# Two transformer layers on one core: cross attention scores by masked keys, and first-layer outputs computed turned, with values stationary in column halves

**Profiler page.** One profiled execution on the slowest core, in us unless ns is written; L12 is line 12 of the kernel. 1 busy time (PEld: TensorE's weight loads), 2 busy tenths in 40 slices (PEclk: granted clock), 3 DMA queues, 4 the chain that ended last, 5 costly groups with the idle time before them and its releaser, 6 DMA issues.

```text
span 1978.2 us, 50059 instructions
## 1 busy us (share of the span) xinstructions
PE 1733.7 (88%) x14101; PEld 1421.2 (72%) x14102; DVE 1468.8 (74%) x4549; ACT 1248.9 (63%) x4727; POOL 962.6 (49%) x1754
## 2 busy tenths in 40 slices
PE   3999999999999487899999999999999998588890
PEld 2888888888888465777777777777777777456660
DVE  1667777777777525888898989988989888556665
ACT  2666666666666134888887878877878887322224
POOL 2224334343343324555665665665666553346664
PEclk9999999999999587999999999999999999689995
DMA  6200000000000114000000000000000000011114
GB/s 205 58 9 16 10 15 13 12 15 10 15 13 9 46 37 138 12 10 16 14 10 14 15 9 15 14 9 15 14 9 15 13 6 7 22 42 49 50 46 133
DMA packets 76595, 58.43 MB, mean 30 GB/s; under 512 B 20928, under 2 KB 68192, under 8 KB 76256
## 3 DMA queue, kind: packets, MB, share of 16 engines
q1 hardware_dynamic: 63728, 37.30, 6.8%
q0 software_dynamic: 8448, 17.35, 3.9%
q10 hardware_dynamic: 4336, 2.75, 0.5%
HBM read 35.83 MB, written 19.44 MB: 28 GB/s over the span
## 4 chain that ended last, share of the span: by engine, by line
PE 43%; DVE 9%; issue 4%; ACT 4%; POOL 1%; DVEq 1%; DMA 1%; ACTq 0%; SPq 0%; POOLq 0%
PE bank L1808 12%; PE bank L2034 8%; PE bank L2077 5%; PE bank L2109 4%; PE bank L2221 3%; PE bank L2233 3%; DVE probs L1480 3%; ACT probs L984 2%; PE bank L2091 2%; PE bank L2121 1%; PE bank L2055 1%; PE bank L1933 1%; DVE a_wp L1441 1%; DVE probs L1494 1%; PE bank L2092 0%
## 5 line engine op out<-in xcount | busy, mean ns | idle before, releaser
L984 ACT ACTIVATE probs<-probs,neg_top 128x130 f32<-128x130 f32 (+1 forms) x1024 | 397.4, 406 | 2.9 <-DVE neg_top L1488 2.1
L1808 PE MATMUL bank<-ident,probs 128*128 128x128 f32 x1624 | 247.0, 288 | 56.7 <-DVE null_pT L1123 23.8
L1808 PEld LDWEIGHTS bank<-ident,probs 128*128 128x128 f32 x1624 | 199.8, 150 | 104.5 <-issue 66.1
L984 ACT ACTIVATION_READ_ACCUMULATOR probs<-probs,neg_top 128x1 f32 x1024 | 209.1, 204 | 0.0
L1123 DVE COPY pT<-bank 128x512 f32<-128x512 f32 (+2 forms) x272 | 153.6, 565 | 63.2 <-PE bank L1808 60.6
L715 POOL TENSOR_TENSOR r_norm<-norm,minus_half 128x32 f32<-128x32 f32 x32 | 173.9, 5436 | 42.7 <-DVE norm L1435 42.7
L879 ACT ACTIVATE probs<-bank,neg_top 128x128 f32<-128x128 f32 x512 | 180.4, 383 | 0.0
L867 ACT ACTIVATE pT<-bank 128x512 f32<-128x512 f32 x192 | 114.4, 596 | 67.7 <-PE bank L1808 66.8
L2077 PEld LDWEIGHTS bank<-v,pT 128*128 128x128 f32 x1024 | 128.3, 197 | 35.3 <-issue 21.4
L1808 PEld LDWEIGHTS bank<-ident,o 128*128 128x128 f32 x832 | 98.8, 143 | 74.9 <-issue 47.3
L1808 PE MATMUL bank<-ident,o 128*128 128x128 f32 x832 | 135.3, 281 | 19.7 <-issue 15.1
(11 more groups left out here) (346 smaller groups left out, 4969.8 us busy)
## 6 DMA issues: line engine op xcount, KB each, us to landing
f_w<-in_L_ffn_W SPq DMA_DIRECT2D x32, 256.0 KB, 4.8
probs<-lists SPq DMA_DIRECT2D x72, 64.5 KB, 1.8
f_w<-results_of SPq DMA_DIRECT2D x16, 256.0 KB, 4.4
ctx_in<-in_ctx SPq DMA_DIRECT2D x64, 48.0 KB, 1.8
xin<-in_x SPq DMA_DIRECT2D x32, 64.0 KB
rows_in<-t_b SPq DMA_DIRECT2D x1, 2048.0 KB, 12.4
xin<-X SPq DMA_DIRECT2D x32, 64.0 KB
t_b<-in_L_ffn_b SPq DMA_DIRECT2D x1, 2048.0 KB, 10.7
```

Source lines behind the costliest of these rows:

```text
L984: done = nc.scalar.activation(probs[:, unit % 2, k, first:], sims[:, unit % 2, k, first:], ACT.Exp, bias=neg_top[:, unit, k:k + 1], accum_ ...
L1808: return nc.tensor.transpose(out, src, ident[0:k, 0:k])
```

**Starting point.**

- median of 3 runs: 1981.51 us (1981.15 to 1984.31)
- the profiled execution: 1980.06 us, its span 1978.2 us
- TensorE (PE) busy: 1733.7 us, 88%
- VectorE (DVE) busy: 1468.8 us, 74%
- ScalarE (ACT) busy: 1248.9 us, 63%
- GpSimd (POOL) busy: 962.6 us, 49%
- chain that ended last: PE 43%, DVE 9%, ACT 4%

**Computes.**

```python
# layer 0, self attention: 16 heads of 64
attn = softmax(einsum('bnqd,bnkd->bnqk', q, k) * 64 ** -0.5, axis=-1)
o = einsum('bnqk,bnkd->bnqd', attn, v)
y = o.reshape(..., 16 * 64) @ w_proj + b_proj + x

# layer 1, cross attention: 16 heads of 8
q = (query @ Wq + bq).reshape(B, Nq, 16, 8)
k = (key_value @ Wk + bk).reshape(B, Nkv, 16, 8)
attn = softmax(clip(einsum('bhqd,bhkd->bhqk', q, k) * 8 ** -0.5, -10000, 10000), axis=-1)
```

**Change tried.** In the first layer the outputs are computed turned: values stationary (64 columns), turned probabilities streamed (128 columns), the even heads of a group into partitions 0 to 63 and the odd ones into 64 to 127. The inverse sums are spread over 512 columns by ScalarE, turned by TensorE, copied to SBUF by ScalarE, and VectorE multiplies the turned outputs by them. The turning of the outputs and both copies of it are gone. In the second layer the keys are masked instead of the queries: four copies of the keys, each with one head's rows of every group of 32, form one stream of 512 columns, and a row group's scores are one matmul.

```diff
-        A_ORDER = [(4, "O1", -1), (0, "xT", 1), (5, "OT0", -1), (2, "tT", 0), (3, "cT", 1), (0, "qk0", 1),
-                   (7, "OT1", -1), (4, "S10", 0), (2, "S11", 0), (5, "Y", -1), (6, "v0", 0), (7, "P00", 0),
-                   (1, "P01", 0), (5, "C", -4), (0, "qk2", 1), (7, "tnr", -1), (3, "qk3", 1), (1, "qk1", 1), (5, "x2T", -2),
-                   (4, "O0", 0), (6, "x1T", -1), (7, "v1", 0), (2, "vT", -1), (3, "tn", 0), (4, "P10", 0),
+        A_ORDER = [(2, "R1", -1), (4, "OT1", -1), (0, "xT", 1), (2, "tT", 0), (3, "cT", 1), (0, "qk0", 1),
+                   (4, "S10", 0), (2, "S11", 0), (5, "Y", -1), (6, "v0", 0), (7, "P00", 0),
+                   (1, "P01", 0), (5, "C", -4), (0, "qk2", 1), (7, "tnr", -1), (3, "qk3", 1), (1, "qk1", 1), (7, "R0", 0), (5, "x2T", -2),
+                   (4, "OT0", 0), (6, "x1T", -1), (7, "v1", 0), (2, "vT", -1), (3, "tn", 0), (4, "P10", 0),
...
 # ScalarE
-            def a_o_copy(s):
-                copy(AQ, "OT0", s, oT[:, 0, 0:4, :], lambda b: b[:, :].rearrange("p (c t) -> p c t", c=4))
+            def a_inv_spread(s, g):
+                act.wait_ge(a_inv_ready[g], s.times(1, 1))
+                if s.start > 0:
+                    read(act, AQ, f"R{g}", Seq(s.start - 1, s.reg))
+                nc.scalar.activation(a_wide[g].rearrange("p (j a d) -> p j a d", j=4, a=2),
+                                     inv_sum[:, g, :].rearrange("p (a j) -> p j a", a=2).unsqueeze(3).broadcast_to([128, 4, 2, HD]),
+                                     ACT.Copy).then_inc(a_wide_ready[g], 1)
+            def a_inv_copy(s, g):
+                if s.start > 0:
+                    taken(act, AQ, f"OT{g}", Seq(s.start - 1, s.reg))
+                copy(AQ, f"R{g}", s, a_inv[g], lambda b: b[:, :])
...
             def a_half(h):
                 a_qk_copy(h(0), 2)
+                a_inv_copy(h(-1), 1)
                 a_x_turned(h(1))
                 ctx_side(h(0))
-                a_o_copy(h(-1))
...
                 a_exps(h(0), 1, 0)
+                a_inv_spread(h(0), 0)
                 ctx_norm_row(h(-1))
                 a_exps(h(0), 1, 1)
                 a_qk_copy(h(1), 3)
+                a_inv_copy(h(0), 0)
...
                 a_p_copy(h(0), 1)
+                a_inv_spread(h(0), 1)
...
             def x_keys(s):
-                copy(DQ, "kx", s, x_kT[:, s.parity, :], lambda b: b[:, 0:T], ACT.Identity, bias=x_bk[:, 0:1])
+                b = read(act, DQ, "kx", s)
+                for a in range(4):
+                    done = nc.scalar.activation(x_keys_masked[s.parity][:, a, :], b[:, 0:T], ACT.Identity,
+                                                scale=in_group[:, a:a + 1], bias=in_group_bk[:, a:a + 1])
+                drained(DQ, "kx", done)
...
             def x_queries(s):
-                b = read(act, DQ, "qx", s)
-                for a in range(4):
-                    done = nc.scalar.activation(x_q[:, a, :], b[:, 0:T], ACT.Identity,
-                                                scale=in_group[:, a:a + 1], bias=in_group_bq[:, a:a + 1])
-                drained(DQ, "qx", done)
+                copy(DQ, "qx", s, x_q, lambda b: b[:, 0:T], ACT.Identity, scale=XHD ** -0.5, bias=x_bq[:, 0:1])
...
 # VectorE
             def a_outputs(s, g):
+                b = read(dve, AQ, f"OT{g}", s)
+                taken(dve, AQ, f"R{g}", s)
+                drained(AQ, f"OT{g}", nc.vector.tensor_tensor(
+                    oT[:, 0, 4 * g:4 * g + 4, :], b[:, :].rearrange("p (c t) -> p c t", c=4), a_inv[g].rearrange("p (c t) -> p c t", c=4),
+                    ALU.mult))
+            def a_inverses(s, g):
                 for par in range(2):
                     taken(dve, AQ, f"S{g}{par}", s)
-                links_inv[g](dve, s, nc.vector.reciprocal(inv_sum[:, g, :], row_sum[:, g, :]))
-                b = read(dve, AQ, f"O{g}", s)
-                done = nc.vector.tensor_tensor(
-                    o[:, 0, g * BANK:(g + 1) * BANK].rearrange("p (j a d) -> p j a d", j=4, a=2),
-                    b[:, :].rearrange("p (j a d) -> p j a d", j=4, a=2),
-                    inv_sum[:, g, :].rearrange("p (a j) -> p j a", a=2).unsqueeze(3).broadcast_to([128, 4, 2, HD]),
-                    ALU.mult)
-                drained(AQ, f"O{g}", done)
-            def a_o_copy(s):
-                copy(AQ, "OT1", s, oT[:, 0, 4:8, :], lambda b: b[:, :].rearrange("p (c t) -> p c t", c=4))
+                if s.start > 0:
+                    dve.wait_ge(a_wide_ready[g], s.times(1))
+                nc.vector.reciprocal(inv_sum[:, g, :], row_sum[:, g, :]).then_inc(a_inv_ready[g], 1)
...
                 a_list_rows(h(-4), 0)
+                a_inverses(h(0), 0)
                 a_p_copy(h(0), 0)
...
                 x1_norm2(h(-1))
+                a_inverses(h(0), 1)
                 a_p_copy(h(0), 1)
...
 # TensorE
                 for h in range(UNIT):
-                    done = nc.tensor.matmul(b[:, h * HD:(h + 1) * HD], pT[:, g, h % 2, (h // 2) * T:(h // 2 + 1) * T],
-                                            v[:, s.parity, (UNIT * g + h) * HD:(UNIT * g + h + 1) * HD], start=True, stop=True)
-            def a_o_turn(s, g):
-                b = fill(pe, AQ, f"OT{g}", s, [f"O{g}"])
+                    done = nc.tensor.matmul(b[HD * (h % 2):HD * (h % 2) + HD, (h // 2) * T:(h // 2 + 1) * T],
+                                            v[:, s.parity, (UNIT * g + h) * HD:(UNIT * g + h + 1) * HD],
+                                            pT[:, g, h % 2, (h // 2) * T:(h // 2 + 1) * T], start=True, stop=True)
+            def a_inv_turn(s, g):
+                pe.wait_ge(a_wide_ready[g], s.times(1, 1))
+                b = fill(pe, AQ, f"R{g}", s)
                 for c in range(4):
-                    done = turn(b[:, c * T:(c + 1) * T], o[:, 0, (4 * g + c) * 128:(4 * g + c + 1) * 128], 128)
+                    done = turn(b[:, c * T:(c + 1) * T], a_wide[g][:, c * 128:(c + 1) * 128], 128)
...
             def a_half(h):
+                a_inv_turn(h(-1), 1)
                 a_outputs(h(-1), 1)
                 a_x_turn(h(1))
-                a_o_turn(h(-1), 0)
                 ctx_side(h(0))
                 a_ctx_turn(h(1))
                 a_qk(h(1), 0)
-                a_o_turn(h(-1), 1)
                 a_scores(h(0), 1)
...
                 a_qk(h(1), 1)
+                a_inv_turn(h(0), 0)
                 x2_turn(h(-2))
                 a_outputs(h(0), 0)
...
             def x_scores(s, g):
-                for a in range(4):
-                    for par in range(2):
-                        rows = slice(32 * (2 * g + par), 32 * (2 * g + par) + 32)
-                        done = nc.tensor.matmul(banks[par][:, a * T:(a + 1) * T], x_q[rows, a, :], x_kT[rows, s.parity, :],
-                                                start=True, stop=True)
+                for par in range(2):
+                    rows = slice(32 * (2 * g + par), 32 * (2 * g + par) + 32)
+                    filled(DQ, f"X{g}{par}", nc.tensor.matmul(banks[par][:, :], x_q[rows, :],
+                                                              x_keys_masked[s.parity][rows, :, :].rearrange("p a t -> p (a t)"),
+                                                              start=True, stop=True))
...
                 x_scores(h(-1), 0)
+                x_scores(h(-1), 1)
                 places(h(-3), DQ, chosen, CHOOSING)
-                x_scores(h(-1), 1)
```

More of the change, by code:

```diff
@@ L230, in build @@
         o = sb("o", 128, UNROLL, INNER)
+        a_wide = [o[:, 0, g * BANK:(g + 1) * BANK] for g in range(2)]
+        a_inv = [o[:, 1, g * BANK:(g + 1) * BANK] for g in range(2)]
         oT = sb("oT", 128, UNROLL, CHUNKS, T)
@@ L239, in build @@
         t_norm_l = sb("t_norm_l", 128, 1, 128)
-        t_norm_row = sb("t_norm_row", 128, UNROLL, T)
+        x_kT = sb("x_kT", 128, 4, T)
+        t_norm_row = x_kT[:, 0:UNROLL, :]
         v_norm2, v_norm = sb("v_norm2", 128, UNROLL), sb("v_norm", 128, UNROLL)
@@ L260, in build @@
         null_alibi = sb("null_alibi", 128, 2, 2, UNIT // 2, NNULL)
-        in_group, in_group_bq = sb("in_group", 128, 4), sb("in_group_bq", 128, 4)
+        in_group, in_group_bk = sb("in_group", 128, 4), sb("in_group_bk", 128, 4)
         f_w1, f_w2 = sb("f_w1", 128, E, HID), sb("f_w2", 128, E, FCH, D)
@@ L295, in build @@
         null_p, null_pT = sb("null_p", 128, UNROLL, 2 * HEADS), sb("null_pT", 2 * HEADS, T)
-        x_kT = sb("x_kT", 128, UNROLL, T)
         x_v = sb("x_v", 128, UNROLL, 4 * (4 * 32 + XHD))
-        x_q = o[:, 1, 0:4 * T].rearrange("p (a t) -> p a t", a=4)
+        x_q = o[:, 1, 7 * T:8 * T]
+        x_keys_masked = [o[:, 1, 0:4 * T].rearrange("p (a t) -> p a t", a=4), x_kT[:]]
         x_inv, x_oT, x_wide = (o[:, 1, n * T:(n + 1) * T] for n in (4, 5, 6))
@@ L356, in build @@
         neg_top_ready = [sem(f"neg_top_ready{g}") for g in range(2)]
-        links_inv = [Links(sem(f"dve_inv{g}"), 1) for g in range(2)]
```

(40 more changed lines are left out.)

**Effect.** Change in run time: +0.65%.

The changed kernel took 1997.44 us (median of 4 runs, 1992.56 to 1998.73), against 1982.91 us for the kernel before on the same chip: a ratio of 1.0065, 95% interval 1.0041 to 1.009. The profiled execution took 1992.56 us, with a span of 1990.2 us, 12.0 us more than before. TensorE's busy time fell by 61 us all the same.

What follows compares the result with a forecast made beforehand. The prediction took TensorE to bound the first layer, with VectorE nearly as busy as TensorE in the second. It summed 1981.5 - 25 (first layer) - 8 (second layer) to about 1948 us, range 1924 to 1970.

Steps and rivals of the forecast that it cites:

- 25 us from the first layer: First layer: 54 us from shorter output groups, less 29 us of new waits over 32 sequences.
- 8 us from the second: Second layer: the part counted of the gain from cross scores in four matmuls instead of 16.
- column halves overlap: First-layer outputs: groups of eight heads fall from 2.00 to about 1.16 us, 0.84 us twice per sequence, 54 us.
- New waits take 0.9 us per sequence: First layer: 0.5 us at the second scores plus 0.4 us at the second values, 29 us over 32 sequences.
- The second scores: First layer: TensorE reaches them about 1.4 us earlier and waits 0.5 us for VectorE's multiplication to free their bank.
- The wait of the second values for the copied inverses: First layer: the bank of the second values' half waits for the copied inverses, an estimated 0.4 us.
- the reasoning with VectorE: Second layer: VectorE is busy 268.54 of 300 us beside TensorE's 278.44, so only about 8 us are counted.
- The strongest way to a slower kernel: First layer: TensorE stalls over 2 us per sequence, ending near 1992 us; chance of a slower kernel 0.06.
- new ring of ScalarE and VectorE: First layer: sums, spreading, turning, copying, multiplying; ScalarE gets net three more instructions per sequence, about 0.60 us each.

Runs made afterwards that it cites:

- the first-layer part alone: Kernel before with only the change's first-layer pieces and `A_ORDER`, old cross attention, plus 24 idle instructions at VectorE's start: 1959.41 us, ratio 0.989.
- the cross-attention part alone: Kernel before with only the masked keys and four 512-column score matmuls, old first layer, plus 24 idle instructions at VectorE's start: 1956.18 us, ratio 0.9866.

**Why the prediction was wrong.**

The prediction was a time 33 us shorter than before, 25 us from the first layer and 8 us from the second; the kernel became 14.5 us slower, a ratio of 1.0065. The main cause is a term that the sum did not have: the place of VectorE's code, which the prediction took to cost nothing without saying so. By removing instructions of VectorE ahead of it, the change moved VectorE's second-layer loop by 8 instructions (from its 1213th to its 1205th), to a place where part of the loop has to be fetched again in each pass. VectorE then stood idle, with no other engine holding it back, for 4.9 to 5.3 us at the top of ten passes, 51.0 us in all, and TensorE restarted at a lower granted clock (0.56 over the next 6.8 us of the pass looked at). With 24 idle instructions put ahead of VectorE's code, the changed kernel took 1939.12 us instead of 1997.44, and the stalls and the instruction packets inside the loop were gone. The old kernel, without any of the change but with its VectorE code moved by 248 instructions, took 2045.03 us, with 51.1 us of the same stall.

What the Trainium skill says bears on this. Its page "Runtime: NRT & Kernel Launch", section "Instruction fetch mechanics", gives most engines a memory of two blocks of 16 KiB, 256 instructions each, and says that a taken branch to a target outside those two blocks waits for a DMA fetch. The traces agree: a body of 275 or 279 instructions ran without packets at one place and with five packets of 8 KB in each pass at another, and a move by 248 forward acted as one by 8 back, 256 instructions apart. An estimate from that page's figures is that a body of this length stays in two blocks unless it begins in about the last 20 instructions of one. The places tried fit this estimate, but no run shows where the bad stretch begins.

Point by point:

- *TensorE bounds the first layer, and column halves overlap, so that a group of eight heads falls from 2.00 to about 1.16 us.* Right in mechanism, and a little less in size. The group is recorded with 1.09 us. From start to next start the two groups of a sequence fell from 1.73 and 1.83 us to 1.03 us each (means of over 20 sequences), so 1.5 us per sequence were gained, 49 us in all, where twice 0.84 us and 54 us had been counted.

- *New waits take 0.9 us per sequence, which leaves 25 us.* The sum is right: the mean spacing fell from 19.09 to 18.50 us, so 0.9 us of the 1.5 were lost again. With the group's smaller gain, 18 to 20 us were left (the first layer took 571.3 us instead of 591.4, and 573.0 with the first-layer part alone). Of its two terms one is right. The second scores, which wait for VectorE's multiplication, start 0.75 us after the instruction ahead of them instead of the 0.22 us that it needs elsewhere; these 0.53 us were estimated at 0.5. (The table below lists 11.5 us of them as idle time, 0.36 us per sequence.) The wait of the second values for the copied inverses, estimated at 0.4 us, hardly shows (0.8 us in all). Groups of the changed kernel (busy us, mean ns, idle before and its releasers):

```profile
L1887 PE MATMUL bank<-qkT 64*128 64x128 f32 x1024 | 74.5, 284 | 12.4 <-DVE oT L1169 11.5 <-ACT qkT L870 0.8
L1863 PE MATMUL bank<-a_wv,xT 128*128 128x512 f32 x128 | 68.6, 618 | 2.2 <-ACT probs L882 1.1 <-ACT o L870 0.8
```

The other 0.4 us lie around the two groups of outputs, in spacings too small to be listed as waits: the turn right behind a group holds the next instruction back for 0.26 or 0.29 us instead of 0.12, also behind the group where nothing waits for copied inverses. What causes this was not tested.

- *VectorE is nearly as busy as TensorE in the second layer, so only 8 us of the cross scores' gain arrive.* Wrong: with the cross-attention part alone the second layer took 884.4 us instead of 903.6, 19 us less, and by another way. The scores of a sequence went from twice 1.09 us to 1.07 us for all four matmuls, start to next start. Of those 1.1 us hardly anything arrives: among sequences at the full clock the spacing fell from 28.63 to 28.55 us, about 2 us in all. That little arrives fits the reasoning with VectorE, which was busy for 88% of the layer before and 91% after, but no run shows that VectorE is what holds it. The gain is one of the granted clock, for which the sum had no term. With the old scores TensorE fell to its lower level 12 times in the layer, each time within 0.5 us behind the start of a matmul of these scores, and 12 of 26 sequences took 30.35 us on average; with the new ones it fell twice, elsewhere. Why the old scores bring the clock down stays open.

- *The strongest way to a slower kernel is that the new ring of ScalarE and VectorE stalls TensorE in the first layer by over 2 us per sequence.* It did not happen: the waits there came to 0.9 us. The slower time came from the second layer, by a way that the prediction did not name.

So without the refetching the change makes 1939.12 us, 9 us below the predicted 1948. That this is so close is partly luck: the first layer gave 5 to 7 us less than counted, and the second 11 us more, nearly all by the clock.

**What to carry to other kernels.**

A loop of a few hundred instructions on one engine can change the kernel's time by 3% through nothing but the place of its code, as the old kernel did here. So a change that adds or removes instructions ahead of such a loop is judged only after looking for instruction packets inside the loop and for idle time put down to "issue" at its top. The packets are the safer sign, since the shorter stall was put down to TensorE. If they are there, move the loop with some idle instructions (24 here) before the change is kept or dropped; this one looked like a loss of 0.65% and was a gain of 2.2%.

Before a gain is put down to shorter matmuls, compare sequences at the same granted clock. Here 19 us seemed to come from shorter scores, and about 2 us did.

**What the runs showed of the hardware.**

- The refetch stalls VectorE by 4.9 to 5.4 us or by 2.6 to 2.7 us per pass, eight instructions apart (the old kernel moved by 248 and by 240). Two instruction packets of 8 KB start in each of the long stalls, one in each of the short ones. Which part of the code is fetched when was not resolved: the packets' records carry no address.
- A stall of another engine costs more than its length. Over ten passes the second layer lost 55.7 us to 51.0 us of stalls in the changed kernel; right after one, eight scores took 2.08 us at a granted clock of 0.56, against 1.16 us.
- Four matmuls of 32 rows and 512 columns, each on its own row group, took 1.07 us together; sixteen of 128 columns in two pairs of row groups had taken twice 1.09 us.
- TensorE's clock can fall without an idle engine. In the kernel before it fell to the lower level 12 times between 800 and 1660 us, each time during the cross scores as two groups of eight matmuls of 32 rows and 128 columns, and TensorE had no idle time in the 6 us ahead. With the same scores as four matmuls of 32 rows and 512 columns it never fell there.
